# Graph network with four layers: part of the second edge pass's rows picked by one-hot matmuls instead of gathered

## The chip, the cores and the metric

The kernel runs on one core of a Trainium2 chip. The metric is the device time of one execution in microseconds (us); lower is better. The engines are TensorE (PE, its weight loads PEld), VectorE (DVE), ScalarE (ACT), GpSimd (POOL) and SyncE (SP).

## The reference, cut to what matters

Four layers on a graph of 3125 nodes with 128 features and 100000 edges sorted by destination. Each layer's result is added to `x` and normalised. The change lies in the second layer's pass over the edges:

```python
# layer 0: msg = (x @ weight[type])[src], summed by dst
# layer 1
msg = jnp.concatenate([x[src], edge_attr], axis=1)         # 128 + 32
h = leaky_relu(msg @ W1.T, 0.01)                           # 80 wide
summed = segment_sum(h, dst); deg = segment_sum(1, dst)
out = leaky_relu(concat([x, summed / max(deg, 1)]) @ W2.T + b2, 0.01)
# layers 2 and 3 use sums over the same edges
```

Since `msg @ W1.T` is a part of the node and a part of the edge, the kernel computes a table `y = x @ W1a.T` (3125 x 80) once and needs `y[src]` for each edge.

## The kernel before, in words

Edges are taken 512 at a time, a **slot**, four edges (T = 4, "tiles" of 128) in each of 128 partitions. Four slots are a **turn**; there are 49 turns. There are two edge passes (`edge_pass(l)`, l = 0, 1), and between and behind them phases over the 3125 nodes in five chunks of 625. The third and fourth layer take their sums by dense matmuls (L742) with a matrix of edge counts that the first pass builds. Each engine has a program of its own in which everything runs in the order written, and engines wait for each other by semaphores. Nothing is reordered, so this order is what the prediction follows.

The second pass, slot b, engine by engine:

- ScalarE (`edge_pass`, `slot_indices`): copies the slot's source indices to `idx` (L448), its parameters to `parg` (L448), waits for TensorE's transpose of the slot's edge features and copies it to `eaT` (L448, output "keys"). Behind slot 3 of each turn it sums a piece of the count matrix (L484), then the next turn's slot 0 begins.
- POOL (`gathers`, L386): waits for `idx` and issues four indirect DMAs, each of which fetches 128 rows of the table from DRAM into `rows[:, b, k]`.
- TensorE: `transpose_edges` for the **next** slot (L653, the wait for ScalarE's copy, then L655, the product with the edge weights), then `group`: it loads a register, waits for the slot's messages, and adds them by destination with four one-hot matmuls (`add_rows`, L674).
- VectorE (`group`): loads a register; `build` for the **next** slot: the one-hots by destination (L1174), then the wait for its rows and edge product, the sum of both (L1186) and the leaky relu (L1190); then it waits for this slot's L674 and adds the result to the sums (`add`, L1196). A branch for slots with more than one range of destinations follows.
- SP (`edge_loads`, L297): loads each slot's edge features, 64 KB.

In the first pass VectorE also builds for each slot one-hots of 626 and 126 columns (L1168, L1172), from which TensorE counts edges (L665, L667).

In the node phase between the passes POOL only clears the sums (L409). The table goes through `tabs` in SBUF to DRAM, chunk by chunk (L343).

The functions before are printed here:

## Time and profile before

| | us |
|---|---|
| median of 3 runs | 2519.16 |
| lowest, highest | 2514.49, 2520.83 |
| profiled execution, its own time | 2515.72 |
| its span, first to last instruction | 2513.8 |
| first edge pass (gathers L386 from table_rel) | 978 for 780 of 784 gathers |
| second edge pass | 978 |

The profile gives each engine's busy time, groups of instructions by line with what ended the idle time ahead of them, and a timeline. "issue" is time in which an engine waited for nothing that the profile shows. PEclk is the granted TensorE clock: 1.00 is 2.4 GHz, 0.50 is 1.2 GHz.

### The profile page before, as it was taken

What the parts mean: (1) busy time and instruction counts of PE and PEld (TensorE: products, weight loads), DVE (VectorE), ACT (ScalarE), POOL (GpSimd) and SP (SyncE); (2) the same over time, 40 slices, a digit from 0 to 9 for tenths busy, and PEclk for the clock granted to TensorE, in tenths of its full rate; (3) what the DMA queues carried; (4) which work ended last, traced back from release to release, by engine and by line L of the source; (5) the groups of instructions that cost most, each with busy time, mean ns of one, the idle gap of its engine ahead of it and who ended that gap; (6) DMA issues with size and microseconds to landing.
All of it is one profiled execution on the core that took longest, in us unless ns stands there. A gap on an engine that the chain in (4) does not pass through costs nothing.

```text
span 2513.8 us, 35185 instructions
## 1 busy us (share of the span) xinstructions
PE 1750.0 (70%) x7208; PEld 1223.1 (49%) x7209; DVE 1187.3 (47%) x3612; ACT 452.3 (18%) x1257; POOL 1554.2 (62%) x1613
## 2 busy tenths in 40 slices
PE   4788888888888888865565656656565565468696
PEld 2465656565665656553333333333333333347575
DVE  2566666666666666662222222222222223846556
ACT  2300000000000000011111112111111211444353
POOL 0477777777777777717777777777777774221000
PEclk9755555555555555565555555555555555579898
DMA  5411111111111111112222222211222221000000
GB/s 141 148 52 52 52 53 52 52 52 53 52 53 53 52 52 52 53 25 48 46 46 45 47 45 46 47 45 46 46 46 46 46 46 27 16 11 11 16 6 21
DMA packets 101614, 119.46 MB, mean 48 GB/s; under 512 B 33029, under 2 KB 72788, under 8 KB 101586
## 3 DMA queue, kind: packets, MB, share of 16 engines
q0 software_dynamic: 50176, 83.59, 13.6%
q1 hardware_dynamic: 50774, 34.34, 5.0%
q10 hardware_dynamic: 636, 1.20, 0.2%
q8 instruction: 12, 0.20, 0.0%
q14 instruction: 16, 0.13, 0.0%
HBM read 100.37 MB, written 18.65 MB: 47 GB/s over the span
## 4 chain that ended last, share of the span: by engine, by line
POOL 43%; issue 33%; PE 9%; DVE 8%; DMA 2%; ACT 2%; ACTq 1%; DVEq 0%; POOLq 0%; PEldq 0%; PEld 0%; SPq 0%
POOL turns L386 43%; PE p L742 6%; PE p L752 1%; DMA turns<-table_rel,idx 1%; PE p L674 1%; DMA counts<-in_edge_type 1%; ACT turns L448 1%; ACTq L505 1%; DMA turns<-table_msg,idx 1%; DVE shared L1300 1%; DVE shared L1101 0%; DVE shared L1090 0%; DVE shared L1089 0%; DVE acc L1304 0%; DVE small L1091 0%
## 5 line engine op out<-in xcount | busy, mean ns | idle before, releaser
L386 POOL DMA_INDIRECT turns<-table_msg,idx x784 | 740.3, 944 | 255.2 <-issue 233.1
L386 POOL DMA_INDIRECT turns<-table_rel,idx x784 | 742.4, 947 | 242.5 <-issue 241.9
L674 PE MATMUL p<-turns 128*128 128x25 f32 x1568 | 373.1, 391 | 187.3 <-DMA turns<-table_rel,idx 187.3
L674 PEld LDWEIGHTS p<-turns 128*128 128x128 f32 x1568 | 349.1, 328 | 284.6 <-DMA turns<-table_rel,idx 284.6
L674 PE MATMUL p<-turns,shared 128*81 128x25 f32 x1568 | 252.7, 315 | 321.6 <-DVE shared L1190 312.1
L674 PEld LDWEIGHTS p<-turns,shared 128*81 128x81 f32 x1568 | 229.0, 253 | 503.9 <-DVE shared L1190 491.5
L665 PE MATMUL p<-late 128*125 128x500 bf16 x784 | 437.2, 634 | 5.7 <-DVE turns L1174 5.0
L1186 DVE TENSOR_TENSOR shared<-p,turns 128x320 f32<-128x320 f32 x196 | 96.3, 492 | 513.0 <-DMA turns<-table_msg,idx 513.0
L655 PE MATMUL p<-w1b,keys 128*128 128x320 f32 x392 | 281.0, 821 | 71.9 <-ACT keys L448 71.9
L1168 DVE TENSOR_SCALAR late<-iota,turns 128x626 bf16<-128x626 f16 x784 | 268.9, 405 | 126.0 <-ACT turns L448 123.3
L667 PE MATMUL p<-late 128*125 128x125 bf16 x784 | 243.3, 310 | 0.0
L665 PEld LDWEIGHTS p<-late 128*125 128x125 bf16 x784 | 175.8, 224 | 117.5 <-issue 116.5
L448 ACT ACTIVATE idx<-keys 128x4 int32 x196 | 40.3, 206 | 909.2 <-DVEq L1227 908.8
L1174 DVE TENSOR_TENSOR turns<-iota,turns 128x100 f32<-128x100 f32 x392 | 102.2, 261 | 202.6 <-issue 201.9
L448 ACT ACTIVATE keys<-p 128x128 f32<-128x128 f32 x196 | 54.4, 277 | 791.8 <-PE p L653 791.8
L1196 DVE TENSOR_TENSOR early<-early,p 128x25 f32 (+1 forms) x392 | 68.8, 176 | 246.1 <-PE p L674 246.1
L667 PEld LDWEIGHTS p<-late 128*125 128x125 bf16 x784 | 180.2, 230 | 0.0
L1201 DVE TENSOR_TENSOR counts<-counts,p 125x500 f32 (+1 forms) x392 | 170.8, 478 | 0.0
L400 POOL CAST turns<-counts 125x3125 bf16 x10 | 29.7, 2969 | 226.3 <-PE p L742 177.0
L1172 DVE TENSOR_SCALAR late<-iota,turns 128x126 bf16<-128x126 f16 x784 | 167.7, 289 | 0.0
L655 PEld LDWEIGHTS p<-w1b,keys 128*128 128x128 f32 x392 | 97.8, 310 | 130.0 <-ACT keys L448 130.0
L742 PE MATMUL p<-late,turns 125*125 125x396 bf16 x625 | 109.8, 335 | 28.2 <-ACT turns L448 22.1
(174 smaller groups left out, 1553.4 us busy)
## 6 DMA issues: line engine op xcount, KB each, us to landing
turns<-table_rel,idx POOLq DMA_INDIRECT x784, 2.5
turns<-table_msg,idx POOLq DMA_INDIRECT x784, 2.4
keys<-in_edge_attr SPq DMA_DIRECT2D x195, 64.0 KB, 1.8
table_rel<-counts SPq DMA_DIRECT2D x25, 448.0 KB
table_att<-shared SPq DMA_DIRECT2D x5, 288.8 KB
x<-in_x SPq DMA_DIRECT2D x1, 1400.0 KB
table_sum<-shared SPq DMA_DIRECT2D x5, 280.0 KB
out<-x SPq DMA_DIRECT2D x5, 280.0 KB
```

The costliest lines, as they stand in the source:

```text
L386: pool.indirect_dma_start(rows[:, b, k, 0:TABW[l]], None, tables[l].ap(), bass.IndirectOffsetOnAxis(ap=idx[:, b, k:k + 1], axis=0),).then_ ...
L448: return act.activation(to, frm, ACT.Copy)
L655: pe.matmul(p1[:, b % 2, 0:T * HID], eaT[:, b % 2, :], w1b[:, :, :].rearrange("p k h -> p (k h)"), start=True, stop=True).then_inc(s_q, 1)
L665: pe.matmul(p0[0:SB, par, 0:KEYS - SB], lohot[:, par, k, 0:SB], keyhot[:, par, k, 0:KEYS - SB], start=(k == 0), stop=(k == T - 1))
L667: pe.matmul(p1[0:SB, par, 0:SB], lohot[:, par, k, 0:SB], keyhot[:, par, k, KEYS - SB:KEYS], start=(k == 0), stop=(k == T - 1))
L674: last = pe.matmul(p2[0:wide, par, 0:VW], what, hot[:, par, k, :], start=(k == 0), stop=(k == T - 1))
L742: last = pe.matmul(dense_bank[j][:, 0:wide], cbf[cbf_slot[j]][:, h, :], parts[l][:, h, 0:wide], start=(h == 0), stop=(h == VW - 1))
L1168: dve.tensor_scalar(keyhot[:, par, k, :], iota16[:, :], keys[:, k:k + 1], None, ALU.is_equal).then_inc(s_built, 1)
L1172: dve.tensor_scalar(lohot[:, par, k, :], iota16[:, 0:SB + 1], sources[:, k:k + 1], None, ALU.is_equal).then_inc(s_built, 1)
L1174: dve.tensor_tensor(hot[:, par, :, :], iota[:, 0:VW].unsqueeze(1).to_broadcast([P, T, VW]), places.unsqueeze(2).to_broadcast([P, T, VW]), ...
L1186: dve.tensor_tensor(hbuf[:, par, :, 0:HID], p1[:, par, 0:T * HID].rearrange("p (k h) -> p k h", k=T), rows[:, b, :, 0:HID], ALU.add).then_ ...
L1201: dve.tensor_tensor(pairs, pairs, bank.rearrange("p (h d) -> p h d", d=VW), ALU.add).then_inc(s_done, 1)
```

## The change

Of the third slot of each turn (`PB` = 2) only the first of four tiles is gathered (`by_pool`). The other three, 384 edges, get their rows by matmul: for each of 25 windows of 125 nodes VectorE compares the source numbers (less 1562, in f16, spread along the free dimension and equal in all partitions) with the window's nodes (`source_onehots`, one comparison of 384 columns a window), and TensorE multiplies the 125 x 128 one-hots with the window's table rows (`pick_rows`), which POOL has split into three bf16 pieces side by side, 240 columns (`split_messages`). The 25 windows accumulate in three PSUM banks; two reductions add the three pieces into `rows` (`read_picked`). The 25 windows of the next turn are spread over four slots as 7, 6, 6, 6 (`PQ`): VectorE builds quarter b in slot b, TensorE multiplies quarter b - 1 in slot b, and the last quarter in the following turn's slot 0. SP loads 512 source numbers a turn into all 125 partitions (`load_sources`), and ScalarE casts 384 of them (`source_row`). The transposed edge features move to free columns of the bank of L655, as the picks use their old place.

In the first pass the four comparisons of 126 columns (L1172) become one instruction of 504.

```diff
@@ -53,6 +53,12 @@
 POOLS = (4,)
 ACTS = (0, 1, 2, 3)
 STEPS = {1: (8, 1), 2: (13, 8), 3: (12, 6), 4: (13, 0)}
+PB = 2
+PK = 1
+PT = T - PK
+PIECES = 3 * HID
+MID = N // 2
+PQ = (0, 7, 13, 19, NW)
...
@@ -298,10 +324,22 @@
                              ea[bass.ds(start, parts * T), :].rearrange("(p k) r -> p (k r)", k=T)
                              ).then_inc(s_eas[b], 16)
 
+            def load_sources(start):
+                for lo, hi in SPLIT:
+                    sp.dma_start(sbc[lo:hi, :, :].rearrange("p k e -> p e k"),
+                                 src[bass.ds(start, GE)].rearrange("(e k) -> e k", k=T).partition_broadcast(hi - lo)
+                                 ).then_inc(s_src_in, 16)
+
+            sp.wait_ge(s_prod[1], NC + 1)
+            sp.wait_ge(s_steps[1], STEPS[1][0] * NC)
+            load_sources(PB * GE)
             with sp.Fori(0, NI - 1) as i:
                 for b in range(SLOTS):
                     sp.wait_ge(s_free[1], i * SLOTS + (b + 1))
                     load(b, i * (SLOTS * GE) + b * GE, P)
+                    if b == 0:
+                        sp.wait_ge(s_srow, i + 1)
+                        load_sources(i * (SLOTS * GE) + (SLOTS + PB) * GE)
             for b in range(SLOTS):
...
@@ -382,11 +423,11 @@
                     for b in range(SLOTS):
 
                         hold(pool, "pool", s_iready[l], i * SLOTS + (b + 1))
-                        for k in range(T):
+                        for k in range(by_pool(l, b)):
                             pool.indirect_dma_start(
                                 rows[:, b, k, 0:TABW[l]], None, tables[l].ap(),
                                 bass.IndirectOffsetOnAxis(ap=idx[:, b, k:k + 1], axis=0),
-                            ).then_inc(s_rows[l][b], 16)
+                            ).then_inc(s_rows[min(l, 2)][b], 16)
 
...
 
+            def split_messages(c):
+
+                def step(n, ins):
+                    ins.then_inc(s_split_steps, 1)
+                    hold(pool, "pool", s_split_steps, c * 5 + n)
+
+                hold(pool, "pool", s_tab[1], c + 1)
+                rows_in = tabs[:, :, 0:HID]
+                part = [ypieces[:, bass.ds(c * CH, CH), m * HID:(m + 1) * HID] for m in range(3)]
+                step(1, pool.tensor_copy(part[0], rows_in))
+                step(2, pool.tensor_tensor(yleft[:, :, :], rows_in, part[0], ALU.subtract))
+                step(3, pool.tensor_copy(part[1], yleft[:, :, :]))
+                step(4, pool.tensor_tensor(yleft[:, :, :], yleft[:, :, :], part[1], ALU.subtract))
+                step(5, pool.tensor_copy(part[2], yleft[:, :, :]))
+                pool.sem_inc(s_ysplit)
+
+            pool.sem_inc(s_ysplit)
+            with pool.Fori(0, NC - 1) as c:
+                split_messages(c)
             pool.wait_ge(s_copied[1], NC)
             pool.memset(accT[0:HID + 1, :], 0.0).then_inc(s_zeroed, 1)
+            split_messages(NC - 1)
             pool.wait_ge(s_tabout[1], TURN * NC)
...
                 to_sbuf(idx[:, b, :], (keyT if l == 0 else srcT)[:, bass.ds(g, 1), :]
                         .rearrange("p a k -> p (a k)")).then_inc(s_iready[l], 1)
 
+            def source_row(s):
+
+                act.wait_ge(s_src_in, s * TURN + TURN)
+                act.activation(srow[:, :, :], sbc[:, PK:T, :], ACT.Identity, bias=middle[:, 0:1]).then_inc(s_srow, 1)
+
...
@@ -475,7 +543,11 @@
                         if l == 1:
 
                             act.wait_ge(s_etp, g + 1)
-                            to_sbuf(eaT[:, b % 2, :], p0[:, b % 2, 0:P]).then_inc(s_ets, 1)
+                            to_sbuf(eaT[:, b % 2, :], p1[:, b % 2, T * HID:T * HID + P]).then_inc(s_ets, 1)
+                        if more and l == 1 and b == 1:
+
+                            act.wait_ge(s_shot, i * NW + NW)
+                            source_row(i + 1)
                     if l == 1:
 
...
@@ -698,17 +776,36 @@
                                 count_pairs(par)
                             add_rows(b, par).then_inc(s_xvisit[l], 1)
 
+                def pick_rows(s, q):
+
+                    if q == 0:
+                        pe.wait_ge(s_pread, s * 2 + 1)
+                    pe.wait_ge(s_shot, s * NW + PQ[q + 1])
+                    for w in range(PQ[q], PQ[q + 1]):
+                        for t in range(PT):
+                            last = pe.matmul(picked[t], srchot[:, w, t, :], ypieces[:, w, :],
+                                             start=(w == 0), stop=(w == NW - 1))
+                    last.then_inc(s_picked, 1)
+
                 if l == 1:
                     transpose_edges(0, 0)
+                    pe.wait_ge(s_ysplit, NC + 1)
+                    pe.wait_ge(s_prod_read[1], NC + 1)
+                    for q in range(3):
+                        pick_rows(0, q)
                 with pe.Fori(0, NI - 1) as i:
                     for b in range(SLOTS):
                         if l == 1:
                             transpose_edges(*((i, b + 1) if b < SLOTS - 1 else (i + 1, 0)))
                         group(i, b)
+                        if l == 1:
+                            pick_rows(*((i, 3) if b == 0 else (i + 1, b - 1)))
                 for b in range(SLOTS):
                     if l == 1 and b < SLOTS - 1:
                         transpose_edges(NI - 1, b + 1)
                     group(NI - 1, b)
...
@@ -1168,9 +1265,10 @@
                             dve.tensor_scalar(keyhot[:, par, k, :], iota16[:, :], keys[:, k:k + 1], None,
                                               ALU.is_equal).then_inc(s_built, 1)
                         if sources is not None:
-                            for k in range(T):
-                                dve.tensor_scalar(lohot[:, par, k, :], iota16[:, 0:SB + 1], sources[:, k:k + 1], None,
-                                                  ALU.is_equal).then_inc(s_built, 1)
+                            dve.tensor_tensor(lohot[:, par, :, :],
+                                              iota16[:, 0:SB + 1].unsqueeze(1).to_broadcast([P, T, SB + 1]),
+                                              sources.unsqueeze(2).to_broadcast([P, T, SB + 1]), ALU.is_equal
+                                              ).then_inc(s_built, 1)
                     dve.tensor_tensor(hot[:, par, :, :], iota[:, 0:VW].unsqueeze(1).to_broadcast([P, T, VW]),
                                       places.unsqueeze(2).to_broadcast([P, T, VW]), ALU.is_equal).then_inc(s_built, 1)
...
@@ -1181,14 +1279,41 @@
                     onehots(par, parg[:, b, 0, :], parg[:, b, 1, :], parg[:, b, 2, :], s_hot[l])
                     if l == 1:
 
-                        dve.wait_ge(s_rows[l][b], i * (16 * T) + 16 * T)
+                        dve.wait_ge(s_rows[l][b], i * (16 * by_pool(l, b)) + 16 * by_pool(l, b))
                         dve.wait_ge(s_q, i * SLOTS + (b + 1))
+                        if b == PB:
+                            dve.wait_ge(s_pread, i * 2 + 3)
                         dve.tensor_tensor(hbuf[:, par, :, 0:HID],
                                           p1[:, par, 0:T * HID].rearrange("p (k h) -> p k h", k=T),
                                           rows[:, b, :, 0:HID], ALU.add).then_inc(s_h, 1)
                         dve.wait_ge(s_h, i * (2 * SLOTS) + (2 * b + 1))
                         dve.scalar_tensor_tensor(hbuf[:, par, :, 0:HID], hbuf[:, par, :, 0:HID], 0.01,
                                                  hbuf[:, par, :, 0:HID], ALU.mult, ALU.max).then_inc(s_h, 1)
+
+                def source_onehots(s, q):
+
+                    dve.wait_ge(s_srow, s + 1)
+                    for w in range(PQ[q], PQ[q + 1]):
+                        dve.tensor_scalar(srchot[:, w, :, :], srow[:, :, :], nodes[:, w:w + 1], None,
+                                          ALU.is_equal).then_inc(s_shot, 1)
+
+                def read_picked(i):
+
+                    dve.wait_ge(s_picked, i * 4 + 4)
+                    dve.tensor_reduce(rows[:, PB, PK:PK + 2, 0:HID],
+                                      p0[:, :, 0:PIECES].rearrange("p t (m f) -> p t f m", m=3), X, ALU.add
+                                      ).then_inc(s_pread, 1)
+                    dve.tensor_reduce(rows[:, PB, PK + 2, 0:HID],
+                                      p3[:, 0, 0:PIECES].rearrange("p (m f) -> p f m", m=3), X, ALU.add
+                                      ).then_inc(s_pread, 1)
+
+                def pick_ahead(i, b, more):
+
+                    if more:
+                        dve.wait_ge(s_picked, i * 4 + (b + 1))
+                        source_onehots(i + 1, b)
+                    if b == 0:
+                        read_picked(i)
 
                 def add(par, first, s_done):
 
...
@@ -1246,12 +1371,20 @@
                     setup(dve.memset(hbuf[:, :, :, HID], 1.0))
                     dve.wait_ge(s_zeroed, 2)
                     dve.sem_inc(s_free[1], SLOTS)
+                    dve.sem_inc(s_pread)
+                    dve.wait_ge(s_ysplit, NC + 1)
+                    for q in range(4):
+                        source_onehots(0, q)
                     build(0, 0)
                 with dve.Fori(0, NI - 1) as i:
                     for b in range(SLOTS):
                         group(i, b, (i, b + 1) if b < SLOTS - 1 else (i + 1, 0))
+                        if l == 1:
+                            pick_ahead(i, b, True)
                 for b in range(SLOTS):
                     group(NI - 1, b, (NI - 1, b + 1) if b < SLOTS - 1 else None)
+                    if l == 1:
+                        pick_ahead(NI - 1, b, False)
```

How the program's order moves on **TensorE**, in the second slot of a turn, between `add_rows` of that slot (L674, now L752) and the transpose for the fourth (L653, now L731; "keys" holds the edge features, "late" the source one-hots, "acc" the table's pieces). Before:

```order
L692 UNCONDITIONAL_BRANCH
L653 MATMUL p<-ident,keys 128x128 [waits edge_features_in_3]
L654 REGISTER_ALU
L655 MATMUL p<-w1b,keys 128x320 [waits edge_features_transposed_in_sbuf]
L282 ISA
L282 TENSOR_LOAD ranges
```

and with the change:

```order
L770 UNCONDITIONAL_BRANCH
L782 ISA
L783 ISA [waits picked_rows_read]
L786 MATMUL p<-acc,late 128x240 [waits source_onehots]
L786 MATMUL p<-acc,late 128x240 x20
L731 MATMUL p<-ident,keys 128x128 [waits edge_features_in_3]
L732 REGISTER_ALU
L733 MATMUL p<-w1b,keys 128x320 [waits edge_features_transposed_in_sbuf]
L304 ISA
L304 TENSOR_LOAD ranges
```

21 picks now stand ahead of the transpose, with two waits of their own.

On **VectorE**, in the first slot of a turn, behind `add` and its branch, up to the messages of the third slot ("early" are the sums, "late" the source one-hots, "turns" the rows and destination one-hots). Before:

```order
L1214 UNCONDITIONAL_BRANCH
L282 ISA
L282 TENSOR_LOAD ranges
L282 ISA x2
L1180 REGISTER_ALU
L1174 TENSOR_TENSOR turns<-iota,turns 128x100 [waits slot_keys_1]
L1186 TENSOR_TENSOR shared<-p,turns 128x4x80 [waits edge_products,rows_in_1_2]
```

and with the change:

```order
L1339 UNCONDITIONAL_BRANCH
L1295 REGISTER_ALU [waits source_chunks_picked]
L1297 TENSOR_SCALAR late<-srow,nodes 125x384 [waits source_rows_cast]
L1297 TENSOR_SCALAR late<-srow,nodes 125x384 x6
L1302 REGISTER_ALU
L1303 TENSOR_REDUCE turns<-p 128x2x80 [waits source_chunks_picked]
L1306 TENSOR_REDUCE turns<-p 128x80
L304 ISA
L304 TENSOR_LOAD ranges
L304 ISA x2
L1278 REGISTER_ALU
L1272 TENSOR_TENSOR turns<-iota,turns 128x100 [waits slot_keys_1]
```

Seven comparisons and two reductions stand between the addition and the next slot's register load; the other slots have six comparisons there and no reduction.

## Rows read from the trace of the kernel before

**Rows 1.** The page: its span, busy time by engine, the chain that ended last

```profile
span 2513.8 us, 35185 instructions
...
PE 1750.0 (70%) x7208; PEld 1223.1 (49%) x7209; DVE 1187.3 (47%) x3612; ACT 452.3 (18%) x1257; POOL 1554.2 (62%) x1613
...
PEclk9755555555555555565555555555555555579898
...
POOL 43%; issue 33%; PE 9%; DVE 8%; DMA 2%; ACT 2%; ACTq 1%; DVEq 0%; POOLq 0%; PEldq 0%; PEld 0%; SPq 0%
```

**Rows 2.** Windows, second and first edge pass: us, busy us (x instructions), PEclk, DMA share

```profile
core 0: us, PE busy (x) PEld busy (x) DVE busy (x) ACT busy (x) POOL busy (x), PEclk, DMA share, GB/s
1135.00:2113.00 978.00, 587.56 (x2148) 346.99 (x2148) 260.03 (x779) 183.90 (x684) 739.39 (x784) 0.50 0.20 46
105.00:1083.00 978.00, 794.77 (x3120) 587.61 (x3120) 620.13 (x2341) 62.51 (x385) 738.50 (x780) 0.50 0.19 52
```

**Rows 3.** Timeline, second pass, slot before a count sum: start us, us, engine, line

```profile
1723.21 0.94 POOL L386 DMA_INDIRECT turns<-table_msg,idx  x1 [0.30 <-issue]
...
1725.66 0.49 DVE L1186 TENSOR_TENSOR shared<-p,turns 128x320 f32<-128x320 f32 x1 [2.37 <-DMA turns<-table_msg,idx]
...
1726.19 0.49 DVE L1190 SCALAR_TENSOR_TENSOR shared<-shared 128x320 f32<-128x320 f32 x1
1726.60 0.17 DVE L1196 TENSOR_TENSOR early<-early,p 81x25 f32 x1
...
1726.74 1.29 PE L674 MATMUL p<-turns,shared 128*81 128x25 f32 x8 [1.67 <-DVE shared L1190]
...
1727.77 0.26 DVE L1174 TENSOR_TENSOR turns<-iota,turns 128x100 f32<-128x100 f32 x1 [1.00 <-issue]
1727.85 0.45 PE L653 MATMUL p<-ident,keys 128*128 128x128 f32 x1
...
1728.34 0.28 ACT L448 ACTIVATE keys<-p 128x128 f32<-128x128 f32 x1 [4.48 <-PE p L653]
1728.59 1.54 ACT L484 ACTIVATE counts<-counts  x1
...
1728.67 1.44 PE L655 MATMUL p<-w1b,keys 128*128 128x320 f32 x2 [0.37 <-ACT keys L448]
...
1730.13 0.19 ACT L448 ACTIVATE idx<-srcT 128x4 int32 x1
```

**Rows 4.** Timeline, second pass, where POOL waited for ScalarE

```profile
1743.59 0.21 ACT L448 ACTIVATE idx<-srcT 128x4 int32 x1
...
1744.47 0.94 POOL L386 DMA_INDIRECT turns<-table_msg,idx  x1 [0.30 <-issue]
```

**Rows 5.** Timeline, first pass, VectorE's comparisons and a gather

```profile
606.73 1.30 DVE L1168 TENSOR_SCALAR late<-iota,turns 128x626 bf16<-128x626 f16 x4 [0.87 <-ACT turns L448]
...
607.95 0.73 DVE L1172 TENSOR_SCALAR late<-iota,turns 128x126 bf16<-128x126 f16 x4
```

**Rows 6.** Groups of instructions by form: gathers of both passes, VectorE's reduction

```profile
L386 POOL DMA_INDIRECT turns<-table_rel,idx x784 | 742.4, 947 | 242.5 <-issue 241.9 <-ACT idx L448 0.6
L386 POOL DMA_INDIRECT turns<-table_msg,idx x784 | 740.3, 944 | 255.2 <-issue 233.1 <-ACT idx L448 22.1
...
L1300 DVE TENSOR_REDUCE shared<-p 125x132 f32<-125x396 f32 x25 | 14.3, 571 | 34.9 <-PE p L742 31.8 <-DVE early L1148 0.8 <-DVE x L1103 0.8
```

**Rows 7.** Timeline, third layer, TensorE at the full clock

```profile
2265.27 4.38 PE L742 MATMUL p<-late,turns 125*125 125x396 bf16 x25
```

**Rows 8.** Windows, node phase ahead of the second pass (columns as rows 2)

```profile
1101.40:1108.00 6.60, 4.81 (x37) 4.03 (x36) 5.40 (x8) 1.90 (x3) 0.00 (x0) 1.00 0.24 55
1108.00:1111.60 3.60, 0.75 (x5) 0.52 (x5) 2.84 (x5) 0.75 (x2) 0.00 (x0) 1.00 0.00 0
1111.70:1125.00 13.30, 11.39 (x50) 10.58 (x50) 10.73 (x15) 2.85 (x6) 2.72 (x1) 0.50 0.10 22
```

**Rows 9.** Timeline, start of the second pass

```profile
1134.98 0.95 POOL L386 DMA_INDIRECT turns<-table_msg,idx  x1 [16.57 <-ACT idx L448]
```

42 lines of the change are left out of this document (35 added, 7 removed).

## The prediction, written before the change was run

> **What bounds the kernel now.** I read the page first. The span is 2513.8 us; TensorE is busy 70% of it, POOL 62%, but the chain that ended last is POOL 43% and "issue" 33% [rows 1]. So I read the stretches: the second edge pass, which the change rebuilds, lasts 978.0 us with 784 gathers on POOL and TensorE busy 588 us, VectorE 260 us; the first lasts as long with TensorE busy 795 us [rows 2]. Two passes with such different work on the other engines and one length, 978/784 = 1.247 us for a gather, are bound by the gather. Its own record is 0.944 us, the other 0.30 is POOL's issue between two gathers [rows 3, 6]. A turn of the second pass (4 slots, 16 gathers) is 978/49 = 19.96 us, a slot 4.99.
>
> The timeline of one slot shows what hangs on the gather [rows 3]: the last gather starts at 1723.21, VectorE's sum of rows and edge products (L1186) starts 2.45 us later, released by that transfer; the next step L1190 and the addition of the sums L1196 follow 0.94 us after it; TensorE's L674 starts with them. TensorE then transposes edge features for the next slot (L653), ScalarE copies them (L448 "keys"), and **only behind this copy, in ScalarE's own order, stand the indices of the following slot** ("idx"). Once a turn ScalarE's count sum L484 stands between the two, so that idx starts 1.79 us after the keys copy (1728.34 to 1730.13). This costs nothing today, as POOL has gathers in hand. But the reserve is small: at some turns POOL already waits for idx, and there it starts 0.67 us after idx ends (1743.59 + 0.21 to 1744.47) [rows 4]; in all 22.1 us of waiting for ScalarE are on record for this pass [rows 6].
>
> **The change part by part.**
>
> *POOL, fewer gathers.* Three of sixteen go: 147 of 784. If the gather stayed the bound, a turn would take 13 x 1.247 = 16.2 us and the pass would save 49 x 3.75 = 184 us. That is the whole possible gain.
>
> *TensorE, 75 matmuls more in a turn*, 240 columns of bf16 with their own weights. At the full clock, 25 matmuls of 396 columns took 4.38 us, 0.175 each [rows 7], so 240 columns take 0.105 us, and 75 take 7.9 us. At 1.2 GHz, at which this pass runs throughout (PEclk 0.50 [rows 2]), they take twice that, 15.8. The rest of a slot takes at 1.2 GHz 0.82 us from L653 to L655 (1727.85 to 1728.67), then 1.44 and 1.29 [rows 3], together some 3.3 with their overlaps; at 2.4 GHz I estimate 2.1, since ScalarE's copy and the load of a register behind L655 don't get faster. So TensorE needs 4 x 2.1 + 7.9 = 16.3 us a turn at the full clock, 4 x 3.3 + 15.8 = 29 at half.
>
> *VectorE, 25 comparisons and 2 reductions more in a turn.* Four comparisons of 626 columns start 0.305 us apart (1.22/4), four of 126 took 0.73, 0.18 each [rows 5]; 384 columns lie between, 0.25 us. 25 make 6.3 us. A reduction of 396 elements takes 0.571 [rows 6]; with 100 elements in 0.26 (L1174 [rows 3]) that is about 1 ns an element, so 480 and 240 elements take 0.66 and 0.41, 1.07 us. Present work of a slot: 1.00 idle for "issue", 0.26, 0.94, 0.17 [rows 3]. Sum 4 x 2.37 + 6.3 + 1.1 = 16.9 us, less what overlaps.
>
> So three engines would need 16 to 17 us a turn. That alone would be a gain. But they now wait for each other in a ring, and **the ring is longer than any of them**. Follow a turn. The indices of slot 0 let POOL start its eight gathers of slots 0 and 1. VectorE's slot 0 builds the messages of slot 1, so it needs those rows. Only behind that, in VectorE's order, come the comparisons for the next turn's first quarter and the reductions that read this turn's picked rows. TensorE's next first quarter (21 matmuls, in slot 1) waits for the reductions, since they empty the banks. Behind the 21 matmuls, in TensorE's order, stands L653 for slot 3; behind its copy on ScalarE stand the count sum and the indices of the next turn's slot 0. The ring is closed. Its parts:
> - idx 0.21 and POOL's start 0.67 [rows 4]
> - seven more gather starts, 7 x 1.247 = 8.73 [rows 2]
> - last start to L1186 2.45, to L1196 0.94, L1196 0.17 [rows 3]
> - the branch behind L1196: part of the 1.00 us of issue there [rows 3]; none to 0.5, I take 0.30
> - 7 comparisons 1.75, two reductions 1.07
> - 21 matmuls at 0.105, 2.20
> - L653 to the copy: 0.49 at half clock (1727.85 to 1728.34), I take 0.30 at full
> - copy to idx with the count sum 1.79 [rows 3]
>
> Sum 20.58 us, against 19.96 now: **+0.62 us a turn, +30 us in 49 turns**. POOL would stand idle for 20.6 - 16.2 = 4.4 us of each turn, in front of slot 0's (and a little of slot 3's) indices. Bounds: without branch cost, and with comparisons at 0.18 (1.26), 19.8; with 0.5, comparisons at 0.305 and matmuls at 1.2 GHz (4.4), 23.4.
>
> *TensorE's clock.* The 57 matmuls ahead of the loop come without a pause, so I expect 2.4 GHz at the start. To keep it is doubtful. In the ring TensorE stands still from the end of slot 1's L674 until the reductions are done, some 2 us, with only sparse f32 work ahead of it. In the node phase the clock was 1.00 while TensorE was busy 4.81 of 6.60 us; then came 3.60 us with 0.75 busy, and the granted clock was 0.50 from there on, through 13.3 us with 11.4 us busy, before it rose again [rows 8]. So I expect it to fall now and then, and to rise again after some slots, as 3.9 us of picks in a slot at 1.2 GHz follow each other without a gap. If one turn in six has its 21 picks at half clock: 8 x 2.2 = +18 us. The Trainium skill ("TensorE: Matmul & The Clock Gate", Part 1) has it that the throttled state is the default and that activity releases it; if the picks alone kept it released, those 18 us would be absent. The first pass speaks against reading that too freely: it is at 0.50 with TensorE busy 81% of the time [rows 2].
>
> *The start of the pass.* Today the first gather starts at 1134.98 [rows 9]. Now POOL splits the last chunk of the table (five operations; it has been idle for 16.6 us there, so the earlier chunks are free) and the first source row has to be loaded behind the table's last store and cast ahead of the indices. About +3 us; none to 10.
>
> *First pass.* The four low-digit comparisons (0.73 us) become one of 504 elements in f32, about 0.67 by the same line as the reductions. VectorE is busy 620 of 978 us there and the pass is bound by gathers, so 0; if the cover were gone it would be worth 3 us. *Source loads* on SP: 250 KB a turn, at a place where no row of slots 0 and 1 is being awaited; 0, at worst 1 us a turn. *ScalarE's cast* of 384 elements stands behind slot 1's copy, ahead of slot 2's indices, whose one gather has slack; 0.
>
> **Sum** on the profiled execution's 2515.7 us (the median of the three runs, 2519.2, lies 0.14% above): 2515.7 + 30 + 18 + 3 = **2567 us**.
>
> **The rivals.**
> 1. *The ring has slack, and the gain comes.* If the indices of slot 0 get ahead of the picks, or if the branch and issue times overlap with VectorE's queue, the busiest engine sets the turn. With VectorE at about 17.2 us: 2515.7 - 49 x 2.76 + 3 = 2383 us. For it: no engine has more than 17 us of work. Against it: each link is the program's order or a semaphore, and idle POOL behind idx is seen already today [rows 4]. It decides from a ring under 19.8 us, 0.8 less than my sum. Chance 0.24, with partial gains.
> 2. *No change*: a ring of 19.8 to 20.1 us, 0.5 to 0.8 less than my sum, which a cheaper branch and shorter comparisons would give. 2516. Chance 0.12.
> 3. *The clock stays at 1.2 GHz.* Then TensorE sets the turn with its 28 to 29 us: 2515.7 + 49 x 8.3 = 2922 us. For it: the first pass at 0.50 throughout. Against it: at half clock TensorE would have no pauses left, and such stretches have raised it. Chance 0.07; half of the pass in this state gives 2720.
> 4. *Comparisons hold up the gathers.* The new comparisons take 6.3 us a turn. If a gather could not be issued during them, a turn of POOL's would be 16.2 + 6.3 = 22.5 us, and the sum 2515.7 + 49 x 2.5 = 2640 us. Against it: in the first pass eight comparisons of this kind run in each slot, and the mean gather is 947 ns against 944 [rows 6]. Chance 0.03. The Trainium skill ("SBUF — State Buffer", Who interferes with whom) says that VectorE's tensor_scalar in its two-port modes locks GpSimd out for the whole instruction; by that rule this rival would be the forecast, and the trace disagrees by the 3 ns.
>
> My forecast, the ring, has 0.54. **The numbers.** Faster by over 0.3% (7.6 us, about what a measurement here can tell): 0.24. Within it: 0.13. Slower: 0.54 + 0.07 + 0.03, less what of my case falls near zero, 0.63. The range takes the ring from 19.0 us (2470) to 23.7 us (2700), which leaves out the full gain and the cold case.
>
> **What would show it.** Right: 637 gathers in the second pass, at 1.25 us apart within a slot, but with POOL waiting for ScalarE's idx some 3 to 4 us a turn; TensorE waiting for VectorE's second reduction in slot 1; PEclk mostly 1.00 in the pass with falls; the first pass as before. Wrong: POOL without waits (rival 1), PEclk at 0.50 and TensorE without pauses (rival 3), gathers longer than 1.0 us (rival 4). If the turn is 20.6 us but TensorE's wait is for something else, the number is right and the ring wrong.

## The result and the profile after

The changed kernel takes **2597.58 us** (median of 4 runs, 2588.66 to 2601.52) against 2518.84 for the kernel before on the same chip: ratio 1.031, 95% interval 1.0279 to 1.0341. It is slower. The profiled span is 2586.8 us, 73.0 longer than before [rows 1]; this profiled execution is the fastest of the four (2588.66 us), and where the median's other 9 us lie no trace shows.

The page of the changed kernel: span, busy time by engine, the granted clock in 40 slices, the chain that ended last, and the gathers' groups of both passes (idle time before them, with its releaser, at the end).

```profile
span 2586.8 us, 44121 instructions
...
PE 1969.4 (76%) x10883; PEld 1472.5 (57%) x10884; DVE 1511.7 (58%) x4347; ACT 492.3 (19%) x1306; POOL 1457.6 (56%) x1493
...
PEclk9755555555555555568898989989899888569899
...
POOL 31%; issue 27%; PE 16%; DVE 13%; DMA 6%; ACT 2%; DVEq 2%; ACTq 1%; POOLq 0%; SPq 0%; PEldq 0%; PEld 0%
...
L427 POOL DMA_INDIRECT turns<-table_rel,idx x784 | 750.9, 958 | 242.1 <-issue 241.8
L427 POOL DMA_INDIRECT turns<-table_msg,idx x637 | 614.6, 965 | 423.9 <-ACT idx L509 242.1
```

147 gathers are gone, and POOL stands still instead: its wait for ScalarE's idx has grown from 22.1 us [rows 6] to 242.1. The same in stretches (columns as rows 2), first and second pass:

```profile
105.00:1083.00 978.00, 787.41 (x3090) 582.03 (x3090) 601.72 (x1744) 62.48 (x385) 741.77 (x776) 0.50 0.19 52
1152.00:2187.00 1035.00, 805.58 (x5822) 596.25 (x5822) 597.85 (x2103) 223.01 (x732) 614.46 (x637) 0.90 0.21 49
```

No engine is busy for more than 806 of the 1035 us. The granted clock is 0.90 in the mean: (1 - 0.90) x 2 x 1035 = 207 us at 1.2 GHz, the rest at 2.4.

Where the 73.0 us came from, by the starts of the gathers: the first one of the kernel 1.9 us later; the first pass (first to last gather) 980.1 to 988.6, +8.5; from there to the first gather of the second pass 54.8 to 62.2, +7.3; the second pass 977.9 to 1033.5, +55.6; behind it -0.3. The first number is no effect of the change: the other kernels below start between 99.5 and 101.0, the changed one at 101.9.

One turn of the second pass in which nothing is disturbed, from the gather at 1574.82 to the one at 1595.38. The timeline (start, duration, engine, line, in brackets the idle time before and what ended it):

```profile
1583.56 0.95 POOL L427 DMA_INDIRECT turns<-table_msg,idx  x1 [0.30 <-issue]
...
1586.07 0.49 DVE L1286 TENSOR_TENSOR shared<-p,turns 128x320 f32<-128x320 f32 x1 [2.00 <-DMA turns<-table_msg,idx]
...
1587.00 0.17 DVE L1321 TENSOR_TENSOR early<-early,p 81x25 f32 x1
...
1587.48 1.69 DVE L1297 TENSOR_SCALAR late<-srow,nodes 125x384 bf16<-125x384 f16 x7 [0.31 <-PE p L786]
...
1589.10 0.65 DVE L1303 TENSOR_REDUCE turns<-p 128x160 f32<-128x480 f32 x1
1589.66 0.40 DVE L1306 TENSOR_REDUCE turns<-p 128x80 f32<-128x240 f32 x1
...
1590.19 2.32 PE L786 MATMUL p<-acc,late 125*128 125x240 bf16 x21 [0.73 <-DVE turns L1306]
...
1592.36 0.27 PE L731 MATMUL p<-ident,keys 128*128 128x128 f32 x1
...
1592.67 0.28 ACT L509 ACTIVATE keys<-p 128x128 f32<-128x128 f32 x1 [4.71 <-PE p L731]
1592.84 1.54 ACT L556 ACTIVATE counts<-counts  x1
...
1594.38 0.19 ACT L509 ACTIVATE idx<-srcT 128x4 int32 x1
...
1595.38 0.94 POOL L427 DMA_INDIRECT turns<-table_msg,idx  x1 [1.93 <-ACT idx L509]
```

It is the ring of the prediction, link by link. The brackets name the link before as what ended the wait, but for that of L1297: it names the picks of the last quarter (L786, 1583.90 to 1587.14), which this wait, for the first quarter's, does not need; they ended 0.03 us before the addition L1321 did, which precedes L1297 in VectorE's order. The ring's parts, with the forecast behind the stroke: eight gather starts 8.74 / 8.73; to L1286 2.51 / 2.45; to L1321 0.93 / 0.94; to the comparisons 0.48 / 0.47; these 1.62 / 1.75; the reductions 1.09 / 1.07; 21 picks 2.17 / 2.20; to the keys copy 0.31 / 0.30; to idx past the count sum 1.71 / 1.79; to the gather 1.00 / 0.88. Sum 20.56 / 20.58 us.

The 48 turns, sorted by what disturbs them: 33 have nothing and last 20.64 us in the mean. In nine the 21 picks of the first quarter ran at least in part at 1.2 GHz ("cold": over 2.8 us from the first's start to the last's, 2.06 at 2.4 GHz) and the turn lasts 22.46. Five contain a pause of POOL's that I can't explain (last section), 21.76; one follows such a pause, 20.76. Mean 21.10. Against 19.96 before, the ring costs 48 x 0.68 = 33 us, the cold picks 9 x 1.82 = 16, the pauses 5 x 1.12 = 6.

### The profile page after: what moved, and what is told of

The parts are those of the page before. It is cut to its first block, busy times and chain, and to the rows that moved or that the text cites. A ratio compares the mean times of both kernels' runs of the same rounds, so it can differ in the third digit from the quotient of the medians.

```text
span 2586.8 us, 44121 instructions
## 1 busy us (share of the span) xinstructions
PE 1969.4 (76%) x10883; PEld 1472.5 (57%) x10884; DVE 1511.7 (58%) x4347; ACT 492.3 (19%) x1306; POOL 1457.6 (56%) x1493
## 4 chain that ended last, share of the span: by engine, by line
POOL 31%; issue 27%; PE 16%; DVE 13%; DMA 6%; ACT 2%; DVEq 2%; ACTq 1%; POOLq 0%; SPq 0%; PEldq 0%; PEld 0%
POOL turns L427 31%; PE p L786 7%; DMA turns<-table_msg,idx 5%; PE p L839 4%; DVE late L1297 2%; PE p L849 1%; DVE turns L1303 1%; DVE shared L1286 1%; DMA counts<-in_edge_type 1%; ACT turns L509 1%; PE p L752 1%; ACTq L581 1%; DVEq L304 1%; DMA turns<-table_rel,idx 1%; DVE shared L1433 1%
## 5 line engine op out<-in xcount | busy, mean ns | idle before, releaser
L427 POOL DMA_INDIRECT turns<-table_rel,idx x784 | 750.9, 958 | 242.1 <-issue 241.8
L427 POOL DMA_INDIRECT turns<-table_msg,idx x637 | 614.6, 965 | 423.9 <-ACT idx L509 242.1
L786 PE MATMUL p<-acc,late 125*128 125x240 bf16 x3675 | 484.9, 295 | 94.4 <-DVE late L1297 54.0
L752 PE MATMUL p<-turns 128*128 128x25 f32 x1568 | 373.0, 391 | 195.0 <-DMA turns<-table_rel,idx 194.9
L752 PEld LDWEIGHTS p<-turns 128*128 128x128 f32 x1568 | 349.1, 328 | 292.2 <-DMA turns<-table_rel,idx 292.2
L786 PEld LDWEIGHTS p<-acc,late 125*128 125x128 bf16 x3675 | 385.6, 109 | 151.5 <-DVE late L1297 75.2
L1297 DVE TENSOR_SCALAR late<-srow,nodes 125x384 bf16<-125x384 f16 x1225 | 313.4, 324 | 51.5 <-issue 38.1
L1286 DVE TENSOR_TENSOR shared<-p,turns 128x320 f32<-128x320 f32 x196 | 95.9, 489 | 382.9 <-DMA turns<-table_msg,idx 352.6
L1321 DVE TENSOR_TENSOR early<-early,p 128x25 f32 (+1 forms) x392 | 68.9, 176 | 265.7 <-PE p L752 265.7
L752 PEld LDWEIGHTS p<-turns,shared 128*81 128x81 f32 x1568 | 130.2, 153 | 164.6 <-issue 97.9
L733 PE MATMUL p<-w1b,keys 128*128 128x320 f32 x392 | 165.5, 505 | 72.2 <-ACT keys L509 72.2
L509 ACT ACTIVATE idx<-keys 128x4 int32 (+1 forms) x196 | 40.3, 206 | 916.2 <-DVEq L1352 915.8
L752 PE MATMUL p<-turns,shared 128*81 128x25 f32 x1568 | 148.7, 234 | 66.8 <-DVE shared L1290 39.0
L733 PEld LDWEIGHTS p<-w1b,keys 128*128 128x128 f32 x392 | 62.5, 201 | 123.9 <-ACT keys L509 123.9
```

What stands on the lines that cost most here:

```text
L427: pool.indirect_dma_start(rows[:, b, k, 0:TABW[l]], None, tables[l].ap(), bass.IndirectOffsetOnAxis(ap=idx[:, b, k:k + 1], axis=0),).then_ ...
L509: return act.activation(to, frm, ACT.Copy)
L733: pe.matmul(p1[:, b % 2, 0:T * HID], eaT[:, b % 2, :], w1b[:, :, :].rearrange("p k h -> p (k h)"), start=True, stop=True).then_inc(s_q, 1)
L752: last = pe.matmul(p2[0:wide, par, 0:VW], what, hot[:, par, k, :], start=(k == 0), stop=(k == T - 1))
L786: last = pe.matmul(picked[t], srchot[:, w, t, :], ypieces[:, w, :], start=(w == 0), stop=(w == NW - 1))
L1286: dve.tensor_tensor(hbuf[:, par, :, 0:HID], p1[:, par, 0:T * HID].rearrange("p (k h) -> p k h", k=T), rows[:, b, :, 0:HID], ALU.add).then_ ...
```

## The experiments

Each kernel is compared with the kernel before on its own chip; against the changed kernel go the ratios (1.031). "Waits" are what lies between POOL's last gather of a slot and the first of the next beyond the usual 1.25 us, summed over the pass.

**e1: ScalarE gives the indices of a slot ahead.** This cuts the ring where ScalarE's order closes it; no work is removed.

```diff
+                if l == 1:
+                    slot_indices(1, 0, 0)
...
-                        slot_indices(l, g, b)
+                        if l == 0:
+                            slot_indices(l, g, b)
                         to_sbuf(parg[:, b, :, :], ...
+                        if l == 1 and (more or b < SLOTS - 1):
+                            slot_indices(1, g + 1, (b + 1) % SLOTS)
```

> ScalarE copies the indices of slot g+1 ahead of its wait for the transposed edge features of slot g, so that POOL's indices no longer stand behind TensorE's picks, the source cast and the count sum; nothing else changes. Ring theory (the turn of the second pass, 21.1 us in the mean, is a ring POOL - VectorE - TensorE - ScalarE - POOL): POOL loses its 4.8 us of waits a turn, a turn falls to 16.3 to 17.5 us (13 gathers of 1.25 us), total 2597.6 - 49 x 3.6..4.8 = 2360 to 2420 us, below the kernel before. Rival A (TensorE's own work is the bound, busy 812 of 1048 us): no change, 2590 to 2605 us. Rival B (gathers are lengthened by VectorE's comparisons and that is the loss): at most 30 us less, POOL's records stay at 0.965 us.

Measured: **2408.21 us**, ratio 0.9571 (0.9557 to 0.9586). 189 us below the changed kernel, 4.3% below before. Most of its second pass (which lasts from 1152.6 to 2004.3) in the windows view, and its gathers:

```profile
1147.00:1990.00 843.00, 713.52 (x5718) 544.60 (x5718) 600.35 (x2075) 219.75 (x721) 610.16 (x629) 0.98 0.27 60
...
L427 POOL DMA_INDIRECT turns<-table_msg,idx x637 | 619.4, 972 | 237.4 <-issue 180.8 <-ACT idx L509 56.6
```

The same matmuls, comparisons and gathers in 852 us (first to last gather) instead of 1033; waits for idx 56.6 us instead of 242.1; and the clock stays up (TensorE's mean pause ahead of the first quarter's picks fell from 0.8 to 0.4 us; 32 us of the pass at 1.2 GHz by the trace's clock records, 207 in the changed kernel). The order made the loss, not the work.

**e2: the count sum earlier.** It leaves the ring intact and shortens one link.

```diff
+                        if l == 1 and b == SLOTS - 1:
+                            hold(act, "act", s_total, i + 1)
+                            act.activation(counted, counted, ACT.Copy, accum_out=...)
                         if l == 1:
                             act.wait_ge(s_etp, g + 1)
...
-                    if l == 1:
-                        hold(act, "act", s_total, i + 1)
-                        act.activation(counted, counted, ACT.Copy, accum_out=...)
```

> ScalarE's count sum (1.54 us, once a turn) stands ahead of its wait for the fourth slot's transpose instead of behind the copy; nothing else changes. Ring theory: the link copy-to-indices shrinks by 1.5 us, total 30 to 75 us less than the changed kernel, 2523 to 2568 us (less than 75 where TensorE's clock falls take its place). Rival A (TensorE's work is the bound) and rival B (gathers lengthened): no change, 2590 to 2605 us.

Measured: 2569.2 us, ratio 1.0193 (1.0161 to 1.0225), 28 us below the changed kernel by times, 1 us above the expected range. The link from the keys copy to idx fell from 1.71 to 0.48 us, and undisturbed turns from 20.64 to 19.54; but only 14 were left, for in 29 of 48 turns the first quarter's picks now ran at 1.2 GHz (mean 21.39 us). One of them, where TensorE had waited longer for the reductions:

```profile
1506.36 4.38 PE L786 MATMUL p<-acc,late 125*128 125x240 bf16 x21 [1.97 <-DVE turns L1306]
```

4.38 instead of 2.3 us. A link saved on the ring made TensorE's pause ahead of these picks longer, 1.7 us in the mean instead of 0.8, and of the 53 us that 48 turns could have won only 28 are left. The granted clock of the whole pass is 0.90 in both kernels: there was no more time at 1.2 GHz than before, but it now fell on the picks that lie on the ring. That the longer pause moved it there is argued, from 2.1 us of pause in the mean ahead of cold first quarters and 1.0 ahead of the others; no run separates the two.

**e3: a smaller first quarter.** Fewer windows in the two links that hold comparisons and picks.

```diff
-PQ = (0, 7, 13, 19, NW)
+PQ = (0, 4, 11, 18, NW)
```

> The 25 windows are spread as 4, 7, 7, 7 instead of 7, 6, 6, 6; all counts of instructions stay. Ring theory: three comparisons (0.24 us each) and nine matmuls (0.105 us each) leave the ring, 1.7 us a turn, total 50 to 85 us less than the changed kernel, 2513 to 2548 us. Rival A (TensorE's sum of work is the bound): no change, since the work is the same, 2590 to 2605 us. Rival B: no change.

Measured: 2528.28 us, ratio 1.0046 (1.0032 to 1.0059), 69 us below the changed kernel. Waits in front of slot 0 fell from 92.7 to 22.2 us; those in front of slot 2 rose from 52.7 to 67, and of slot 3 fell from 86.6 to 77. Moving three windows from one quarter to the others changes no engine's work, so this is the ring as well.

**e6: fewer picks.** Tiles 2 and 3 of the picked ones are multiplied for window 0 alone, so that their messages lack 24 of 25 windows.

```diff
-                        for t in range(PT):
+                        for t in range(PT if w == 0 else 1):
...
-                                             start=(w == 0), stop=(w == NW - 1))
+                                             start=(w == 0), stop=(w == NW - 1 or t > 0))
```

> The changed kernel with tiles 2 and 3 of the picked ones multiplied for the first window alone: 27 matmuls a turn in place of 75 (the messages of these two tiles are wrong, as 24 of their 25 windows are left out); comparisons, reductions, waits and their order stay. Theory (the ring): of the first quarter's 21 matmuls 9 are left, which takes 12 x 0.105 = 1.26 us out of each turn, and more where they ran at half clock: 2510 to 2535 if the clock is as now, 2490 to 2510 if the pass no longer loses its 20 us of half clock, and up to 2560 if less work on TensorE makes it fall more often. Rival (TensorE's own work sets the turn): 48 x 0.105 = 5 us less a turn, until the gathers' 16.2 us bound it: 2350 to 2400. Rival (VectorE's queue sets the turn, with or without TensorE): 2590 to 2600.

Measured: 2551.43 us, ratio 1.0133 (1.0118 to 1.0149). It is the last of the ring's three cases. 48 of 75 matmuls a turn less bought 46 us, 0.9 a turn, not 5. Windows, and the first quarter:

```profile
1152.50:2153.00 1000.50, 682.65 (x3471) 456.31 (x3470) 601.56 (x2103) 223.14 (x735) 611.08 (x635) 0.64 0.21 51
```

```profile
1517.02 1.98 PE L786 MATMUL p<-acc,late 125*128 125x240 bf16 x9 [2.10 <-DVE turns L1306]
```

TensorE spent most of the pass at 1.2 GHz (clock 0.64), where nine picks take 1.98 us, almost the 2.3 of 21 at 2.4 GHz. So the undisturbed ring barely changed (median turn 20.44), and what was won is that no turn is longer than 20.9. TensorE's amount of work is not the bound; the third rival's clock came about, but it counts only in the picks that lie on the ring.

**e11: the cast of the source row behind slot 2's indices.** The changed kernel waits 52.7 us in front of slot 2, where I had seen none. The cause is in ScalarE's group:

```profile
L527 ACT ACTIVATE srow<-shared,middle 125x384 f16<-125x384 int32 x48 | 47.1, 981 | 158.9 <-DVE late L1297 158.9
```

The cast takes 0.98 us and before it ScalarE waits for VectorE's comparisons of the set it overwrites.

```diff
                         slot_indices(l, g, b)
+                        if more and l == 1 and b == PB:
+                            act.wait_ge(s_shot, i * NW + NW)
+                            source_row(i + 1)
...
-                        if more and l == 1 and b == 1:
-                            act.wait_ge(s_shot, i * NW + NW)
-                            source_row(i + 1)
```

> The changed kernel (one comparison, indices not ahead) with the cast of the source row moved behind slot 2's indices, nothing else. In the changed kernel POOL waits 52.7 us in front of slot 2, which my prediction had put at nothing. Theory (the ring sets the turn, these waits lie beside it: what POOL loses in front of slot 2 it would otherwise lose in front of slots 3 and 0): the waits in front of slot 2 fall to under 5 us, those in front of slots 3 and 0 grow by as much, and the time is 2585 to 2600. Rival (the cast's wait is a part of the path): the sum of the waits falls by 30 to 50 us and the time is 2545 to 2570.

Measured: 2584.31 us, ratio 1.0263 (1.0248 to 1.0278). Waits in front of slot 2: 3.8 us; slot 3: 134.6 (86.6 before); sum 235.4 against 232.6. The second pass did not get shorter (1040.6 us), nor the profiled span (2587.8), and an undisturbed turn lasts 20.61 us (20.64 in the changed kernel). The time is 0.7 us under the expected range. Of the 12 us that the times fell, 5 are in the first pass (983.8) and the rest has no place in the profile. So these waits lay beside the path. That the pass is 7 us longer is for the most part one event at its start, a first gather of 5.12 us instead of 1.05:

```profile
1146.74 5.12 POOL L427 DMA_INDIRECT turns<-table_msg,idx  x1 [3.99 <-ACT idx L509]
```

The turn that begins with it lasts 27.0 us instead of 20.9, with its first quarter's picks at 1.2 GHz. The trace of e5 below has the same (5.12 us, 27.1), the other traces haven't; the cause is not known.

**e4 and e5: the one comparison by itself**, put into the kernel before (e4), and taken out of the changed one (e5). My forecast had it at 0.

```diff
-                            for k in range(T):
-                                dve.tensor_scalar(lohot[:, par, k, :], ..., sources[:, k:k + 1], None, ALU.is_equal)
+                            dve.tensor_tensor(lohot[:, par, :, :], ..., sources...to_broadcast([P, T, SB + 1]), ALU.is_equal)
```

> The kernel before with the one low-digit comparison alone. My prediction had it at 0 (first pass bound by gathers, VectorE covered): 2515 to 2522 us, first pass 978 to 980 us between its first and last gather. Rival C, from the changed kernel's trace, where the first pass took 8.5 us longer between its first and last gather: the one f32 comparison of 504 columns lengthens gathers that run beside it, 2525 to 2530 us and gathers L386 from table_rel at 0.955 us or more. Rival D: those 8.5 us are a variation between executions, which this kernel would not show.

Measured: 2529.33 us, ratio 1.0046 (1.0032 to 1.006): +11 us. The first pass takes 990.3 us instead of 980.1, the second is unchanged.

> The changed kernel with the four low-digit comparisons of the first pass back in place of the one. Against before the single comparison alone cost 10 us. Theory (its cost is in the gathers of the first pass, whatever the second pass does): the first pass lasts 980 us again in place of 989, and the time falls by 7 to 12 us, to 2586 to 2591. Rival (the first pass is longer in the changed kernel for another reason, for instance the code or the memory of the new parts): the first pass stays at 987 to 990 and the time at 2595 to 2600.

Measured: 2585.61 us, ratio 1.0265 (1.0245 to 1.0285), 12 us below the changed kernel and 0.4 under the expected range, first pass 982.8. Both ways, the comparison costs some 11 us by the times; by the profiles the first pass fell by 5.8 us only, and the second rose by 5.6 with its long first gather. Where, the timeline of e4 shows:

```profile
500.73 0.96 POOL L386 DMA_INDIRECT turns<-table_rel,idx  x1 [0.30 <-issue]
501.48 0.67 DVE L1168 TENSOR_SCALAR late<-iota,turns 128x626 bf16<-128x626 f16 x2
501.99 1.75 POOL L386 DMA_INDIRECT turns<-table_rel,idx  x1 [0.30 <-issue]
...
502.07 0.68 DVE L1171 TENSOR_TENSOR late<-iota,turns 128x504 bf16<-128x504 f16 x1
502.66 0.26 DVE L1175 TENSOR_TENSOR turns<-iota,turns 128x100 f32<-128x100 f32 x1
...
504.04 0.94 POOL L386 DMA_INDIRECT turns<-table_rel,idx  x1 [0.30 <-issue]
```

and one slot in which nothing happened:

```profile
481.98 0.94 POOL L386 DMA_INDIRECT turns<-table_rel,idx  x1 [0.30 <-issue]
482.02 0.67 DVE L1171 TENSOR_TENSOR late<-iota,turns 128x504 bf16<-128x504 f16 x1
482.62 0.25 DVE L1175 TENSOR_TENSOR turns<-iota,turns 128x100 f32<-128x100 f32 x1
```

A gather takes 0.94 us, that at 501.99 takes 1.75: 0.80 longer, about the 0.85 for which the two TENSOR_TENSORs run (502.07 to 502.92). Twelve gathers of e4's first pass are like it, 9.6 of the 10.2 us. In the changed kernel one is, and 18 last 1.24 to 1.30 us, in all of which the comparison (there L1268) had begun 0.19 to 0.24 us ahead of the gather; where the two began within 0.05 us of each other, none of 94 was longer than 0.96. The Trainium skill ("SBUF — State Buffer", Who interferes with whom) says that a VectorE instruction with two SBUF inputs contends with a GpSimd one that reads SBUF, and adds, as inferred, that the making of descriptors is spared. These gathers agree with the first half; the second they don't bear out.

**e12: a second comparison of that kind.** 320 columns more, whose result nobody reads, ahead of e4's.

```diff
+                            dve.tensor_tensor(spare[:, par, :, :], iota16[:, 0:80]...to_broadcast([P, T, 80]),
+                                              sources...to_broadcast([P, T, 80]), ALU.is_equal)
```

> The kernel before with the one low-digit comparison (as e4, which cost 10.2 us in the first pass) and ahead of it a second one of the same kind with 320 columns in place of 504, whose result nobody reads. Theory (a comparison with two inputs in SBUF beside the gathers lengthens them, by its columns): the first pass is longer by 320/504 of 10 us more, 995 to 998 us in all, and the time 2533 to 2538. Rival (what costs is that the four tensor_scalar comparisons are gone, or where their end stands): the first pass stays at 990 and the time at 2527 to 2531. A queue of VectorE's that becomes the bound would give far more, over 2545.

Measured: 2528.14 us, ratio 1.0045 (1.0031 to 1.0058); the first pass 994.3 us (e4: 990.3), between the two expectations. The time says the rival, so the price of the pass does not go by columns. That of one gather does:

```profile
736.29 2.15 POOL L387 DMA_INDIRECT turns<-table_rel,idx  x1 [0.30 <-issue]
...
736.37 0.48 DVE L1172 TENSOR_TENSOR spare<-iota,turns 128x320 bf16<-128x320 f16 x1
736.77 0.67 DVE L1175 TENSOR_TENSOR late<-iota,turns 128x504 bf16<-128x504 f16 x1
737.37 0.25 DVE L1179 TENSOR_TENSOR turns<-iota,turns 128x100 f32<-128x100 f32 x1
```

1.21 us longer than 0.94, beside three TENSOR_TENSORs that last from 736.37 to 737.62, 1.25 us. But only five gathers of the pass are like it, where e4 had twelve (and many more are longer by 0.1 to 0.3 us). First passes with one comparison lasted between 983.8 (e11) and 997.7 us (e2), those with four between 980.1 and 983.5. So a gather can stand still while such instructions run, and how many do hangs on how the two fall together. In e4 the comparison began 0.04 to 0.07 us behind the gather's start 112 times, and none of these gathers was longer than 0.98 us; it began 0.07 to 0.08 us behind 14 times, and twelve of them stood still. The long gathers of all other kernels with the one comparison lie there too (behind by 0.071 to 0.081 us; of such gathers 10 of 13 in e2, 8 of 9 in e3, all five in e12). Why some 0.03 us decide stays open.

**e7 and e8: both repairs, and the start.** e7 is e1 with the four comparisons. e8 also gives the indices of slot 0 ahead of the first cast. At the start of the changed kernel's second pass stands:

```profile
1147.35 0.78 SPq L329 DMA_DIRECT2D shared<-in_src  x2
...
1150.75 0.98 ACT L527 ACTIVATE srow<-shared,middle 125x384 f16<-125x384 int32 x1 [6.44 <-DMA shared<-in_src]
...
1151.63 0.19 ACT L509 ACTIVATE idx<-srcT 128x4 int32 x1
...
1152.67 1.05 POOL L427 DMA_INDIRECT turns<-table_msg,idx  x1 [4.04 <-ACT idx L509]
```

```diff
+                    slot_indices(1, 0, 0)
                     source_row(0)
...
-                if l == 1:
-                    slot_indices(1, 0, 0)
```

> The version with the indices one slot ahead of the transposed features, and with the four low-digit comparisons back in the first pass. If both effects add: 2408 - 10 = 2396 to 2401 us. If the first pass is longer for another reason than the comparison: 2405 to 2411.

> As e7, and at the start of the second pass ScalarE gives the indices of slot 0 ahead of the cast of the first source row. In the changed kernel the cast waited 6.4 us for the load of that row, ended at 1150.75, and the first gather started at 1152.67, 62.2 us behind the last one of the first pass (before: 54.8); POOL had split the last chunk by 1148.63. Theory (the cast in front of the indices delays the first gathers): the gap falls by 2 to 3.5 us and the time by 0 to 3 us against e7, less than the gap because the picked rows of the first turn need the cast as well. Rival (the start is late through POOL's split alone): gap and time stay as in e7.

Measured: e7 2403.22 us (ratio 0.955, 0.9537 to 0.9563), e8 2401.03 (0.9533, 0.952 to 0.9546). e7 lies between its two expectations: the first pass fell by 6.9 us to 982.9, the second rose by 4.3 to 856.0. e8: the gap fell from 62.4 to 58.9 us, its time by 2.2, which is within the intervals. The load and the cast are half of the 7.3 us; the other 4 were not tried.

**e9 and e10: two slots ahead.** In e8 43 of the 54 us of waits left stood in front of slot 3, behind the cast of the next source row. e9 gives the indices two slots ahead; e10 has e3's quarters as well.

```diff
+                    slot_indices(1, 1, 1)
                     source_row(0)
...
-                        if l == 1 and (more or b < SLOTS - 1):
-                            slot_indices(1, g + 1, (b + 1) % SLOTS)
+                        if l == 1 and (more or b < SLOTS - 2):
+                            slot_indices(1, g + 2, (b + 2) % SLOTS)
```

> e8 with the indices two slots ahead of the transposed features in place of one, so that those of slot 3 no longer stand behind the cast of the source row, which waits for VectorE's comparisons. In e8 POOL still waited for indices 43 us in front of slot 3. Theory (the cast in front of slot 3's indices is what is left of the ring): the waits in front of slot 3 go, a turn takes 16.3 to 16.6 us in place of 17.5, and the time is 2350 to 2370. Rival (another wait ends last there, such as VectorE's own 17 us of work in a turn): the waits move to another slot and the time stays between 2390 and 2402.

Measured: 2365.53 us, ratio 0.9398 (0.9384 to 0.9412). Waits in front of slot 3: 8.9 us; median turn 16.62.

> e9 with 4, 7, 7 and 7 windows in the quarters in place of 7, 6, 6 and 6. Theory (with the indices ahead, the first quarter is no longer on the path): the same as e9 within 6 us. Rival (the chain through the reductions and the first picks still ends a part of the turns): 10 to 30 us less than e9. Other rival (what e3 won came from the other quarters growing): more than e9.

Measured: **2357.39 us**, ratio 0.9365 (0.9352 to 0.9378), 8 us below e9, which is none of the three cases. The second pass fell by 7 us, 4 of them waits for indices, so a little of the ring was probably still in some turns of e9. Windows and gathers of e10:

```profile
1145.00:1958.00 813.00, 707.68 (x5822) 546.28 (x5821) 601.18 (x2101) 234.60 (x727) 618.00 (x635) 1.00 0.27 63
```

```profile
L427 POOL DMA_INDIRECT turns<-table_msg,idx x637 | 620.1, 973 | 195.6 <-issue 192.2 <-ACT idx L509 3.4
```

POOL waits 3.4 us for idx in the whole pass, the clock is 1.00, and 637 gathers take 813.4 us, 1.277 each: the gather is the bound again, and the change brings 159 of the 184 us that its removed gathers are worth. Most of the rest is that a gather now lasts 973 ns instead of 944, 18 us in 637; what lengthens it beside the new work was not tried.

## Why the prediction was right, and where it was not

- *The bound before*, the gather at 1.247 us, held: e10 ends at the same bound with fewer gathers.
- *The ring* was forecast at 20.58 us and came at 20.64 in undisturbed turns, with each of its links in the order predicted. e1 cut it and won 189 us, e2 and e3 shortened it and won 28 and 69, e6 took work mostly from beside it and won 46, a fraction of what TensorE's own work would have given.
- *The clock* was forecast as eight turns at 2.2 us, +18. It was nine at 1.82, +16. That it came so near is luck: "one turn in six" was a guess that no row gave, and a ring 1.1 us shorter made it 29 turns in 48 (e2). Its reach was missed: in e2 and e6 picks at 1.2 GHz took back a part of what a shorter ring had given.
- *Where POOL waits* was wrong: 4.4 us a turn "in front of slot 0's (and a little of slot 3's) indices". It was 92.7 us in front of slot 0, 86.6 of slot 3 and 52.7 of slot 2, in the pass. The step that missed is that "ScalarE's cast of 384 elements" was put at 0: it takes 0.98 us and waits for VectorE. e11 shows that in this kernel it cost nothing, because the ring had the time; in e8 the same cast was what was left, and e9 won 36 us by going past it.
- *First pass, 0* missed: it cost 8.5 us, 11 by e4. I had compared VectorE's time for the two forms (0.73 and 0.67 us; the second is 0.67 in e4, but f16 and not f32 as I wrote) and had seen that VectorE has room; what the form does to the gather beside it I had not asked. The "3 us" that it could be worth was also wrong: 0.06 us in each of 196 slots is 12, I had taken 49.
- *The start, +3* was mis-sized: +7.3.
- *The sum* was +51 us (2567, measured 2597.58), and the span grew by 73. Ring and clock were put at 48 and came at 49; the start was 4 us more; not in the sum were the pauses (6), the first pass (8.5), 1.9 ahead of it and about 1 in the last, incomplete turn. Direction and cause were as forecast; the size was short by 30% of what came, for the most part through the first pass, the pauses and the start.
- *The rivals.* The first (slack in the ring) fell for this kernel and came true with e1. The second (no change) wanted a turn of 19.8 to 20.1 us; it was 20.64. The third (clock at 1.2 GHz throughout) came about in e6 for most of the pass without its price, as the price needs 75 picks. The fourth, comparisons that stop a gather, fell in its form: 25 tensor_scalar comparisons a turn, and the mean gather went from 944 to 965 ns only. Its sign, gathers over 1.0 us, did come, in 114 of 637, none over 1.11.

## What to carry to other kernels

When work is moved from one engine to several, add up the links and not the engines: follow one turn through every in-order queue until it closes, and look for a small instruction (here 0.2 us of indices) that stands behind a large wait only because it was written there. Give what starts the bound engine as far ahead as its buffers allow; that cost a few lines and turned +3.1% into -4.3%, and with two slots and the smaller repairs into -6.4%. A saving on such a loop can lengthen TensorE's pauses, so look at the clock, and at which matmuls run at 1.2 GHz, before and after. And a cheaper form of an instruction is to be priced by what runs beside it too.

## What was not expected of the hardware

- Gathers that stand still beside two-input VectorE instructions, 0.94 us becoming 1.75 and 2.15 (e4, e12).
- Every 104th gather of the changed kernel's second pass (eight turns), at 1338.9, 1506.4, 1674.0, 1843.9, 2012.1 and 2182.4 us, began 3.31 us after POOL had taken the semaphore of its indices, instead of 0.77, with nothing of POOL's on record in between. In the other kernels with the change they stand at the same gathers (the 114th and every 104th behind it). POOL's idle time before them is 2.0 to 3.5 us in e1, 0.9 to 3.1 in e9, and in e10, where POOL waits for next to nothing, 0.9 at the first of them and the usual 0.3 at the others; the kernel before has none. They show where POOL stands idle now and then; the cause stays open.
